# GpSimd's scatters in the first list: full pauses at every fourth transfer in place of a window of two, and pauses between y rows of the first 32 units

### What does this kernel compute?

```python
def _L0_ffn_ref(x, ln_scale, ln_bias, gate_w, Wg, Wu, Wd, sWg, sWu, sWd):
    ...
    probs = jax.nn.softmax(xn @ gate_w.T, axis=-1)
    tk_probs, tk_idx = jax.lax.top_k(probs, 2)
    tk_probs = tk_probs / (jnp.sum(tk_probs, axis=-1, keepdims=True) + EPS)
    ...
    out = _swiglu(xf, sWg, sWu, sWd)
    for e in range(8):
        out = out + w[:, e:e + 1] * _swiglu(xf, Wg[e], Wu[e], Wd[e])
    return out.reshape(B, S, H)
...
x = x + _layernorm(_L0_attn_ref(_layernorm(x), ...))
x = x + _layernorm(_L0_ffn_ref(_layernorm(x), ...))
```

### Which lines change?

In `scatter` the batches from the sixth on no longer wait at each transfer for the one two before it. Like the first five, they wait for all transfers so far ahead of every fourth one. In `scatter_y` GpSimd waits, ahead of every even unit from 2 to 30, until both transfers of the unit before it have landed.

```diff
-WINDOW = 2
...
                 for i in range(2 * NT):
                     t, c = divmod(i, 2)
                     at = k * 2 * NT + i
-                    if (i % LANES if k < FIRST else i) == 0 and at:
+                    if i % LANES == 0 and at:
                         for lane in lane_out:
                             pool.wait_ge(lane, 16 * (at // LANES))
-                    if k >= FIRST and i >= WINDOW:
-                        pool.wait_ge(lane_out[(at - WINDOW) % LANES], 16 * ((at - WINDOW) // LANES + 1))
                     g.indirect_dma_start(slots_dram, ...)
...
                 if k == 0:
                     pool.wait_ge(yi_sb, h + 1)
+                if 0 < n < N1 and n % 2 == 0:
+                    for done in y_out[(n - 1) // HALF % YB]:
+                        pool.wait_ge(done, 16 * ((n - 1) // HALF // YB * HALF + (n - 1) % HALF + 1))
                 for t in range(TILES):
                     pool.wait_ge(y_sb, TILES * n + t + 1)
```

### What did one profiled run look like?

How to read it: one execution, slowest core, us unless ns; L and a number is a source line. 1 busy time by engine, 2 the same in 40 slices (tenths; PEclk the granted TensorE clock), 3 DMA queues, 4 the chain that set the end, 5 groups by cost and what they waited for, 6 DMA issues and landing times.

```text
span 494.5 us, 9259 instructions
## 1 busy us (share of the span) xinstructions
PE 432.7 (88%) x2573; PEld 352.8 (71%) x2574; DVE 328.2 (66%) x1411; ACT 275.2 (56%) x629; POOL 269.2 (54%) x326
## 2 busy tenths in 40 slices
PE   4985999999999999969989999965999998999820
PEld 4764677776768676648859998953999997989410
DVE  6698898989898988927463244910223227985877
ACT  4563575766767666534634646531455553576762
POOL 4000035655465555656656777667777777767600
PEclk9997999999999999969999999996999998999975
DMA  7873001111111111166515566545866659976353
GB/s 229 276 301 103 2 25 50 43 42 43 42 44 44 42 44 48 45 210 193 177 46 183 187 185 188 165 133 160 243 204 199 189 172 402 330 223 237 147 213 127
DMA packets 41557, 73.37 MB, mean 148 GB/s; under 512 B 8772, under 2 KB 23623, under 8 KB 40487
## 3 DMA queue, kind: packets, MB, share of 16 engines
q1 hardware_dynamic: 32870, 54.07, 34.5%
q0 software_dynamic: 8640, 18.76, 10.5%
HBM read 45.41 MB, written 27.39 MB: 147 GB/s over the span
## 4 chain that ended last, share of the span: by engine, by line
PE 46%; DMA 18%; POOL 12%; issue 9%; DVE 7%; SPq 4%; ACT 2%; POOLq 0%; DVEq 0%; ACTq 0%
PE bank_p L888 12%; PE bank_h L898 12%; POOL slots_dram L628 12%; PE bank_g L888 12%; DMA slots_dram<-u_rows,slot_i 11%; PE bank_t L877 4%; DMA keep<-in_L_attn_x 2%; PE bank_g L742 2%; DMA slots_dram<-keep 2%; PE bank_h L742 1%; SPq L434 1%; DMA pair_rows<-routed_dram 1%; DMA xn<-slots_dram 1%; DMA wdn<-in_L_ffn_Wd 1%; DVE keep L1783 1%
## 5 line engine op out<-in xcount | busy, mean ns | idle before, releaser
L628 POOL DMA_INDIRECT slots_dram<-u_rows,slot_i x128 | 123.4, 964 | 145.7 <-DMA slots_dram<-u_rows,slot_i 66.5
L898 PEld LDWEIGHTS bank_h<-wdn,hid_s 128*128 128x128 f32 x568 | 74.8, 194 | 4.4 <-issue 0.8
L888 PE MATMUL bank_g<-xbT,wgu_slots 128*128 128x256 f32 x284 | 75.5, 389 | 1.9 <-issue 1.8
L888 PE MATMUL bank_p<-xbT,wgu_slots 128*128 128x256 f32 x284 | 75.5, 389 | 1.6 <-DVE hid_s L1280 1.6
L898 PE MATMUL bank_h<-wdn,hid_s 128*128 x568 | 75.4, 277 | 0.5 <-issue 0.5
L888 PEld LDWEIGHTS bank_p<-xbT,wgu_slots 128*128 128x128 f32 x284 | 55.2, 195 | 10.2 <-DVE hid_s L1280 2.4
L1280 DVE TENSOR_TENSOR hid_s<-act_s,bank_p 128x512 f32<-128x512 f32 x36 | 24.7, 687 | 55.8 <-PE bank_p L888 39.1
L888 PEld LDWEIGHTS bank_g<-xbT,wgu_slots 128*128 128x128 f32 x284 | 50.1, 197 | 6.4 <-issue 2.3
L1280 DVE TENSOR_TENSOR hid_s<-q_e,bank_p 128x512 f32<-128x512 f32 x35 | 23.9, 684 | 41.8 <-PE bank_p L888 39.8
L638 POOL DMA_INDIRECT routed_dram<-pk,yi x40 | 40.1, 1004 | 13.6 <-issue 9.1
L638 POOL DMA_INDIRECT routed_dram<-pqT,yi x38 | 37.4, 985 | 11.6 <-issue 9.7
(11 more groups left out here) (313 smaller groups left out, 911.4 us busy)
## 6 DMA issues: line engine op xcount, KB each, us to landing
wgu_slots<-wgu_dram SPq DMA_DIRECT2D x71, 256.0 KB
xn<-slots_dram SPq DMA_DIRECT2D x36, 144.0 KB
v<-slots_dram SPq DMA_DIRECT2D x35, 144.0 KB, 2.7
keep<-in_L_attn_x SPq DMA_DIRECT2D x8, 512.0 KB, 3.8
pair_rows<-routed_dram SPq DMA_DIRECT2D x4, 1024.0 KB, 6.4
out_dram<-keep SPq DMA_DIRECT2D x7, 512.0 KB
wgu_dram<-keep SPq DMA_DIRECT2D x2, 1024.0 KB, 6.7
slots_dram<-u_rows,slot_i POOLq DMA_INDIRECT x128, 2.3
```

Of the source, the lines that this page charges most:

```text
L628: g.indirect_dma_start(slots_dram, bass.IndirectOffsetOnAxis(ap=slot_i[par][:, c * NT + t:c * NT + t + 1], axis=0), u_row[par][:, t, :], N ...
L888: last = mm(bank[i % 2][:, c * W:(c + 1) * W], w_unit(i)[:, which * INTER + c * P:which * INTER + (c + 1) * P], xbT[:, i % XDEEP, :], star ...
L898: last = mm(bank[:, t * E:(t + 1) * E], hid[:, i % XDEEP, c * W + t * P:c * W + (t + 1) * P], wdn[:, ds(e, 1), c * E:(c + 1) * E].rearrang ...
```

### What were the times without the change?

| | |
|---|---|
| median of 3 runs | 495.89 us (495.78 to 497.59) |
| profiled execution | 496.23 us, span 494.5 us |
| busy: PE, DVE, ACT, POOL | 88%, 66%, 56%, 54% |
| chain that ended last, by engine | PE 46%, DMA 18%, POOL 12%, issue 9%, DVE 7% |
| L628, scatter of rows | 128 transfers, 964 ns each; idle before them 145.7 us |
| L638, scatter of y rows | 142 transfers, about 970 to 1004 ns each |

### Faster or slower?

The edit cost 7.7% of the run time.

The changed kernel takes 534.11 us, median of 10 runs (532.53 to 536.64), beside 495.84 us for the kernel before: a ratio of 1.0766, 95% interval 1.0735 to 1.0796, 38.3 us more. The span of the profiled execution is 533.1 us, 38.6 us longer than before.

The account below looks back on a forecast made before the run. GpSimd's own order of transfers was taken to bind: about 19 us at the first gate, 9 to 12 us from five more pauses, 27 to 31 us at the second, less a few given back: 522 us, range 512 to 531 us.

Parts of the forecast that it names:

- GpSimd's queue binds and every pause is added to it: Y transfers of units 4 to 19: GpSimd, behind TensorE, issues back to back, 1.27 us each, so every pause lengthens its queue.
- Two gates hand the delay on: SyncE's waits for batch 7's last row transfer and unit 47's y rows: about 19 us later, then 27 to 31 us.
- A pause costs 1.8 to 2.4 us beside traffic: Each full pause in GpSimd's queue: 1.8 us without other traffic, 1.8 to 2.4 us estimated beside weight and row loads.
- 2 us more for each of batches 6 and 7, and 2 us net for batch 5 with the pause ahead of unit 2: Row scatters: batches 6 and 7 2 us more each; batch 5 and unit 2's pause add 4, short waits take 2.
- the window of two: Row scatters, strongest opposing case: the old window is dearer beside traffic; first gate 2 us forward, 494 us; faster 3%.
- The sum was taken at the low end of its own terms: Terms ahead of the gates: seven pauses 12.6 to 17 us, others added; about 19 us first gate, 27 to 31 second.
- A few microseconds come back from VectorE and the load of the pairs: Behind the second gate: VectorE and the load of the pairs may give back a few of the 27 to 31 us.
- the late pauses: Five pauses for units 22 to 30, ahead of the second gate: 9 to 12 us more, with nothing idle to absorb them.

### Why was the prediction wrong in size?

A batch is 1,024 tokens, whose rows GpSimd scatters in 16 transfers; a unit is 256 rows of the experts' work, whose results (y rows) it scatters in two. Two waits of SyncE, called gates here, tie the kernel to GpSimd's queue: the rows of unit 32 are loaded when the last row transfer of batch 7 has landed, and the first pair of rows of the last stage when the y rows of unit 47 have. The main cause of the loss is that GpSimd puts out its transfers in one queue that was already behind TensorE, and that each new wait for a landing stops this queue. Twelve pauses between the y rows of units 4 to 31 lengthened it by 29.6 us (16.2 us for seven and 13.4 us for five), one more ahead of unit 2 added 1.1 us net, and the full pauses in three batches of rows added 7.0 us (3.2, 3.0 and 0.8 us); with 0.4 us from before the change acts, the last y transfer of unit 47 starts 38.2 us later and the kernel ends 38.3 us later. Measured alone, the y pauses cost 27.2 us and the row pauses 8.3 us.

The prediction was 522 us (26 us more), in a range of 512 to 531 us; 534.11 us lies above it. Point by point:

- **GpSimd's queue binds and every pause is added to it: held.** Before, the 32 y transfers of units 4 to 19 stood 1.27 us apart with 0.30 us of issue between them. With pauses ahead of units 22 to 30 alone the kernel took 13.9 us more, although TensorE had been busy all the time from 345 to 398 us.
- **Two gates hand the delay on: the second does, the first only in part.** The last row transfer of batch 7 starts at 356.90 in place of 332.19 us, and the last y transfer of unit 47 at 441.19 in place of 403.02 us. TensorE's longest wait for a unit's rows grew from 6.1 to 29.8 us. At the second gate TensorE waited 14.0 us for weights that SyncE could not issue while it stood in the wait for the y rows. With these 14.0 us to spare, the 24.8 us by which TensorE began unit 32 later did not set the end; and pauses behind the first gate alone cost 13.9 us although that gate came 1.9 us earlier.
- **A pause costs 1.8 to 2.4 us beside traffic: too low in its top.** The least idle time before a paused y transfer was 2.00 us in place of 0.30 us, 1.7 us more. The seven pauses ahead of the first gate cost 16.2 / 7 = 2.3 us each, inside the estimate. The five behind it cost 13.4 / 5 = 2.7 us each; their idle times go up to 3.57 us. The 1.8 us were read from a pause without other traffic; for the 2.4 us beside traffic the prediction showed no row.
- **2 us more for each of batches 6 and 7, and 2 us net for batch 5 with the pause ahead of unit 2: partly off.** Measured were 3.0, 0.8 and 4.3 us (3.2 + 1.1). Batch 7 is cheap because units 0 to 31, the first list of the experts' work, were done and little else moved: its three pauses had 2.10 us of idle time each, beside 46 GB/s of traffic in place of 151 GB/s before. Beside full traffic, with the row pauses alone, that batch took 27.5 us; with the y pauses alone, under the window of two, it took 21.6 us. So full pauses at every fourth transfer, and not the window of two, are the dearer form, beside traffic and without it.
- **The sum was taken at the low end of its own terms: failed.** The terms were 12.6 to 17 us for seven pauses, 2 for batch 7, 2 for batch 6 and 2 net for the rest: 18.6 to 23 us ahead of the first gate. It took 19 us as if that were the middle, and then 27 to 31 us at the second gate where the terms give 27.6 to 35 us. Measured: 24.7 and 38.2 us.
- **A few microseconds come back from VectorE and the load of the pairs: failed.** This turned 27 to 31 us into 26 us. Nothing came back behind the second gate: the second gate moved by 38.2 us and the span by 38.6 us. In the three other runs with whole loads the end of the profiled execution also moved as far as the gate or a little further (5.7 and 6.0 us; 26.7 and 27.3 us; 9.6 and 10.8 us).

So what failed are the sum taken at its low end, the give-back, and the size of two terms, the late pauses and batch 5. Of the 12.3 us that the prediction lacked, the sum and the give-back make up 5.3 us: the middle of its own terms at the second gate is 31.3 us, and it gave 26 us. The remaining 7 us are the size of the terms, by one profile of each kernel: 3 us in the five late pauses, about 1.4 us in the seven early ones and 2.3 us in batch 5, less 0.2 us over batches 6 and 7 together, and 0.4 us from before.

Why a pause costs what it does was tested in part. GpSimd waits for the landing of its last transfer, which came 2.2 to 2.3 us after that transfer's start where little else moved, and goes on 0.8 us later: two transfers with a pause between them start 3.06 us apart in place of 1.27 us. The landing is the greater part of every pause. A longer pause was a later landing: where the landing took 2.93 us, the idle time was 2.77 in place of 2.11 us. The Trainium skill, "DMA: Bandwidth & Descriptors", section "Anatomy of one DMA — SWDGE (gpsimd) path", puts a DMA from GpSimd at about 2.0 us fixed plus its bytes over 436 GB/s, most of the fixed part the confirmation of the write at the target; for the 64 KB of one transfer that would be an estimate of 2.15 us. The trace agrees with the total, with 2.2 to 2.3 us; no run here separates the confirmation from the rest. The excess in single pauses, up to 3.57 us of idle time in the changed kernel, did not come from the bytes of the weight loads: with those cut from 256 to 32 KB the twelve pauses held 31.7 us of idle time in place of 32.8 us, and the change still cost 37.6 us. With the row loads cut from 144 to 16 KB too, they held 29.2 us, in one execution. Both cuts left as many packets as before or more, so whether the mere number of packets delays a landing was not tested, and the long landings are not explained.

### What carries over to other kernels?

Before pricing a wait inside an engine's program, see whether that engine works back to back there (0.30 us of issue between its transfers is such a sign) and which later wait of another queue its last transfer releases; then every pause counts in full, however busy TensorE looks in between. Add the terms at their middle and allow a give-back only where the profile names the idle time that would take it. A queue that both waits for results and issues loads, as SyncE does here, turns the delay of one result into missing weights.

### What did the runs show of the hardware?

- A wait for a landing cost GpSimd at least 1.7 us more than going on (2.00 us idle in place of 0.30 us), and 2.3 to 2.7 us in the mean beside loads. The longest idle time was 3.57 us in the changed kernel and 4.67 us with the y pauses alone.
- These waits hardly depended on the bytes of the weight loads beside them: DMA traffic of the hardware queue went from 54.07 to 38.71 MB, and the idle time of twelve waits from 32.8 to 31.7 us, with as many packets (32,870). Under the window of two, batches 5 to 7 took 24.1, 23.3 and 22.6 us with thin weight loads; with whole ones they took 25.4, 25.75 and 24.8 us in one run and 24.65, 24.96 and 23.29 us in another, so whether that window gains more is not shown.
- From 362 to 368 us, just behind its 29.8 us wait for the rows of unit 32, TensorE had a granted clock of 0.50, the lower level of 1.2 GHz, and 0.96 in the mean from 368 to 372 us; a group of four matmuls took 1.71 us at first and 0.86 us at the upper level of 2.4 GHz. The kernel before had a granted clock of 0.50 too, from 337.6 to 346 us, behind a wait of 6.1 us, and took the same 1.71 us for such a group, so the longer wait cost no more in clock there. Behind the new wait of 14.0 us at the second gate the granted clock was 0.50 again, from 449.9 to 456 us.
